# Expert tiles in two groups of batches, placed beside the attention's last and first slots

### What is the reference?

```python
def ffn(x):                                   # 16 heads of 8, latent 64, causal
    x = x + mla_attention(rmsnorm(x), ...)    # scores, softmax, values, Wo
    n = rmsnorm(x)
    top = argmax(n @ gate_w.T + gate_b)       # 4 experts, hidden 512
    return x + W2[top] @ relu(W1[top] @ n + b1[top]) + b2[top]

x = L0_attn_x                                 # (16, 512, 128) f32
x = x + 0.5 * ffn(layernorm(x))
x = x + mla_attention_with_rope(layernorm(x))
x = x + 0.5 * ffn(layernorm(x))
```

### What does the change do?

The 16 batches are sorted in two groups of 8, each with its own regions in `sorted_dram` and its own plan of 19 tiles, so that a stage has 38 tiles where it had 35. The plan and the clearing of the first group move into the step of batch 15 of the attention; those of the second group stand at tile 8 and at tiles 9 to 16. The tiles begin at slot 8 of the drain: two slots of the drain follow each of the first 13 tiles, on every engine. In e1, from tile 21 on, three slots of a2's prologue follow each tile (54 of its 60 slots); the other 6 follow after the last tile. GpSimd stores the results of a tile one iteration behind its matmuls, as before. Up, transpose and down now have one PSUM buffer each, all within the two `ps_scores`. Weights and rows are loaded two tiles ahead. The making of `wexp_dram` is spread over 8 steps of a1. The diff, cut to its core:

```diff
-CAP = B * T + ROWS
+GROUPS = 2
+GROUP = B // GROUPS
+CAP = GROUP * T + ROWS
 CAP_TILES = CAP // ROWS
-TILES = B * T // ROWS + E - 1
-SORTED = E * CAP
+TILES = GROUP * T // ROWS + E - 1
+STAGE = GROUPS * TILES
+SORTED = GROUPS * E * CAP
+LOADED_AHEAD = 2
+DRAIN_FROM = 8
+DRAIN_SLOTS, AHEAD_SLOTS = 2, 3
+AHEAD_FROM = TILES + 2
+PLAN_STEP, PLAN_SLOT, TAILS_SLOT = B - 1, 4, 8
+PLAN_TILE, TAILS_TILE, FOLD_TILE = 8, 9, 15
+WEIGHTS_SLOT = 4
...
-WEXP_AT = 1, 2, 3, B - 1
+WEXP_AT = 1, 2, 3, 4, 5, 6, 7, 8
...
-        ps_turned = [ps_pv, ps_mix]
+        ps_up, ps_turned, ps_down = ps_scores[0], ps_scores[1][:, 0:ROWS], ps_scores[1][:, T:T + TB * D]
...
+        def after_drain(eng, s):
+
+            before = s["before"]["before"]
+            for done, each in (("q_saved", STORE), ("k_saved", STORE), ("st_ready", NCH), ("pv_ready", 3 * QUADS), ("mT_ready", 2), ("mT_taken", 2),
+                               ("m_in0", STORE), ("m_in1", STORE), ("v_taken", 1), ("rank_link", RANK_LINKS), ("n2_ready", 1)):
+                eng.wait_ge(before[done], each * (before["first"] + B))
...
+        def slots_between(s, step, first, last):
+
+            for at in range(first, last):
+                t, slot = divmod(at, SLOTS)
+                step(s["first"] + t, t % 2, [slot])
+
+        def attention_steps(s, step):
+
+            slots_between(s, step, s["first_at"] + SLOTS * s["ahead"], SLOTS * B + DRAIN_FROM)
+
+        def drain_beside(s, step, i):
+
+            attn = s["before"]
+            at = SLOTS * B + DRAIN_FROM + DRAIN_SLOTS * i
+            if i >= 0:
+                slots_between(attn, step, at, min(at + DRAIN_SLOTS, SLOTS * (B - 1) + attn["last_at"] + 1))
+
+        def prologue_beside(s, step, i):
+
+            at = s["first_at"] + AHEAD_SLOTS * (i - AHEAD_FROM)
+            if i >= AHEAD_FROM:
+                slots_between(s, step, at, min(at + AHEAD_SLOTS, 0))
+
+        def rest_of_attention(eng, s, step, after, after_step):
+
+            ahead = STAGE + 1 - AHEAD_FROM
+            slots_between(s, step, min(s["first_at"] + AHEAD_SLOTS * ahead, 0), 0)
             begin(eng, s)
-            for t in range(start, stop):
-                if after is None or t < stop - AHEAD:
-                    step(t, t % 2)
-                    continue
-                if t == stop - AHEAD:
+            stop = SLOTS * (B - 1) + s["last_at"] + 1
+            stop += -stop % SLOTS
+            for at in range(0, stop):
+                if at == stop - SLOTS * AHEAD:
                     begin_ahead(eng, after)
-                for slot in range(SLOTS):
-                    step(t, t % 2, [slot])
-                    step_ahead(after, after_step, t - (stop - AHEAD), [slot])
+                slots_between(s, step, at, at + 1)
+                if at >= stop - SLOTS * AHEAD:
+                    n = at - stop + SLOTS * AHEAD + after["first_at"]
+                    slots_between(after, after_step, n, n + 1)
...
+        def sp_experts(sp, s, drain, prologue):
...
+            def load_tile(i):
+
+                g, j = divmod(i, TILES)
+                n = s["stage"] * STAGE + i
+                attn = s["before"]
+                if j == 0:
+                    wait_alone(sp, attn["scattered"], STORE * NT * (attn["first"] + GROUP * (g + 1)), spare)
+                    wait_alone(sp, wexp_made, STORE * WEXP_DMAS, spare)
+                    wait_alone(sp, tails_set, (s["stage"] * GROUPS + g + 1) * STORE * E * TB, spare)
+                    wait_alone(sp, s["plan_link"], (s["stage"] * GROUPS + g + 1) * PLAN_LINKS, spare)
+                row = sp.value_load(plan[g][0:1, 0, j:j + 1], min_val=0, max_val=LAST_TILE)
+                if n >= TOKBUFS:
+                    wait_alone(sp, s["y_ready"], 2 * (n - TOKBUFS + 1), spare)
+                sp.dma_start(tok[n % TOKBUFS][:, :, :], place_of(row)).then_inc(s[f"tok_in{n % TOKBUFS}"], 16)
+                e = sp.value_load(plan[g][0:1, 1, j:j + 1], min_val=0, max_val=E - 1)
+                if i == 0:
+                    wait_alone(sp, attn["pv_ready"], 3 * (QUADS * (attn["first"] + B - 1) + 3), spare)
+                if n >= WBUFS:
+                    wait_alone(sp, s["y_ready"], 2 * (n - WBUFS + 1), spare)
+                sp.dma_start(wexp[n % WBUFS], wexp_dram[bass.ds(e, 1), :, :].rearrange("o p c -> p (o c)"))\
+                    .then_inc(s[f"w_in{n % WBUFS}"], 16)
+
+            for i in range(LOADED_AHEAD):
+                load_tile(i)
+            for i in range(0, STAGE + 1):
+                if i + LOADED_AHEAD < STAGE:
+                    load_tile(i + LOADED_AHEAD)
+                drain_beside(s, drain, i)
+                if prologue:
+                    if i == AHEAD_FROM:
+                        tiles_stored(sp, s, 1)
+                        after_drain(sp, a2)
+                    prologue_beside(a2, prologue, i)
...
+            def clear_tail(s, g, n):
+
+                if n == 0:
+                    wait_alone(pool, exp_sems["plan_link"], (s["first"] // B * GROUPS + g) * PLAN_LINKS + 1, spare)
+                e, i = divmod(n, TB)
+                pool.indirect_dma_start(sorted_dram, bass.IndirectOffsetOnAxis(tail[:, e, i:i + 1], 0), nothing[:, :], None)\
+                    .then_inc(tails_set, 16)
...
+                    if s["ffn"] and t - s["first"] == PLAN_STEP and TAILS_SLOT <= slot < TAILS_SLOT + E * TB:
+                        clear_tail(s, 0, slot - TAILS_SLOT)
...
+        def pool_experts(pool, s, drain, prologue):
+
             rows = s["dst"].rearrange("b t d -> (b t) d")
+            for i in range(0, STAGE + 1):
+                if i >= 1:
+                    n = s["stage"] * STAGE + i - 1
+                    wait_alone(pool, s["y_ready"], 2 * (n + 1), spare)
+                    for k in range(TB):
+                        pool.indirect_dma_start(rows, bass.IndirectOffsetOnAxis(targets[n % YBUFS][:, k:k + 1], 0),
+                                                yexp[n % YBUFS][:, k, :], None, bounds_check=B * T - 1, oob_is_err=False)\
+                            .then_inc(s[f"y_out{n % YBUFS}"], 16)
+                drain_beside(s, drain, i)
+                if TAILS_TILE <= i < TAILS_TILE + E * TB:
+                    s["before"]["clear_tail"](s["before"], 1, i - TAILS_TILE)
+                if prologue:
+                    if i == AHEAD_FROM:
+                        after_drain(pool, a2)
+                    prologue_beside(a2, prologue, i)
...
+            act.wait_ge(s["before"]["pv_ready"], 3 * QUADS * (s["before"]["first"] + B))
+            for i in range(-1, STAGE + 1):
+                n = first + i
+                if 0 <= i < STAGE:
+                    name = f"w_in{n % WBUFS}"
+                    act.wait_ge(s[name], STORE * (n // WBUFS + 1))
+                    if n >= 2:
+                        act.wait_ge(s["down_ready"], n - 1)
                     for m in range(HK):
                         if m % 2 == 0:
+                            act.wait_ge(s["up_ready"], HK * n + m + 2)
+                        act.activation(hidden[n % 2][:, m, :], ps_up[:, m * ROWS:(m + 1) * ROWS], ACT.Relu,
+                                       bias=wexp[n % WBUFS][:, B1_AT + m:B1_AT + m + 1]).then_inc(s["relu_done"], 1)
+                if i + 1 < STAGE:
+                    turn(n + 1)
+                drain_beside(s, drain, i)
+                if prologue:
+                    if i == AHEAD_FROM:
+                        after_drain(act, a2)
+                    prologue_beside(a2, prologue, i)
...
+        def pe_experts(pe, s, drain, prologue):
+            first = s["stage"] * STAGE
+
+            def turn(n):
+                name = f"tok_in{n % TOKBUFS}"
+                pe.wait_ge(s[name], STORE * (n // TOKBUFS + 1))
+                if n >= 1:
+                    pe.wait_ge(s["tT_taken"], n)
                 for i in range(TB):
+                    last = pe.transpose(ps_turned[:, i * P:(i + 1) * P], tok[n % TOKBUFS][:, i, 0:D], ident)
                 last.then_inc(s["tT_ready"], 1)
 
+            def up(n):
+                name = f"w_in{n % WBUFS}"
+                pe.wait_ge(s[name], STORE * (n // WBUFS + 1))
+                pe.wait_ge(s["tT_taken"], n + 1)
+                if n >= 1:
+                    pe.wait_ge(s["relu_done"], HK * n)
                 for m in range(HK):
+                    pe.matmul(ps_up[:, m * ROWS:(m + 1) * ROWS], wexp[n % WBUFS][:, W1_AT + m * P:W1_AT + (m + 1) * P],
+                              turned[n % TURNED], start=True, stop=True).then_inc(s["up_ready"], 1)
+
+            def down(n):
+                if n >= 1:
+                    pe.wait_ge(s["tile_link"], 2 * (n - 1) + 1)
                 for i in range(TB):
                     for k in range(HK):
                         if i == 0:
+                            pe.wait_ge(s["relu_done"], HK * n + k + 1)
+                        last = pe.matmul(ps_down[:, i * D:(i + 1) * D], hidden[n % 2][:, k, i * P:(i + 1) * P],
```

(109 more changed lines are left out.)

199 lines of the change are left out of this document (54 added, 145 removed).

### What does the profiler show before the change?

The page is one execution under the profiler, slowest core; times in us unless marked ns, Lnnn a source line. Parts: engine busy times, 40 slices in busy tenths (PEclk is TensorE's granted clock), DMA queues, the critical chain, the costliest instruction groups (busy, mean ns, idle before and its releaser), DMA issues. The chain is left out here.

```text
span 2768.4 us, 59333 instructions
## 1 busy us (share of the span) xinstructions
PE 2373.1 (86%) x18207; PEld 1302.6 (47%) x18207; DVE 1801.2 (65%) x7878; ACT 1679.5 (61%) x2766; POOL 1758.0 (64%) x2114
## 2 busy tenths in 40 slices
PE   1589999999966957999999999958999999999497
PEld 1234444444436833454544545433444444444387
DVE  2668888888832217776767677637888888886122
ACT  1267877787753423655656565535777777777243
POOL 7478989889543444444545443266889898884344
PEclk9999999999988977999999999977999999999699
DMA  2234334243316846465655646223343433431385
GB/s 71 68 78 104 83 93 103 80 106 89 80 37 199 241 116 146 106 137 114 128 123 112 129 110 134 47 62 73 80 104 81 104 94 82 107 86 46 105 245 180
DMA packets 229165, 296.52 MB, mean 107 GB/s; under 512 B 25220, under 2 KB 193611, under 8 KB 219632
## 3 DMA queue, kind: packets, MB, share of 16 engines
q1 hardware_dynamic: 217024, 264.45, 40.3%
q0 software_dynamic: 11392, 27.36, 2.9%
q10 hardware_dynamic: 432, 0.92, 0.1%
HBM read 211.03 MB, written 83.97 MB: 107 GB/s over the span
## 5 line engine op out<-in xcount | busy, mean ns | idle before, releaser
L1420 DVE CUSTOM_DVE_ANT_0 masked<-ps_max,con 128x512 bf16<-128x512 f32 (+3 forms) x3072 | 1395.9, 487 | 470.2 <-PE ps_max L1152 447.7
L822 ACT ACTIVATE probs<-ps_scores 128x1024 f32<-128x1024 f32 x960 | 972.7, 1019 | 407.9 <-PE ps_scores L1137 233.7
L1152 PE MATMUL ps_max<-kstack,qstack 112*128 112x512 bf16 (+3 forms) x3072 | 782.3, 310 | 68.9 <-DVE mx L1420 61.4
L619 POOL TENSOR_SCALAR_AFFINE_SELECT probs<-probs 128x512 f32<-128x512 f32 x768 | 477.6, 637 | 443.7 <-ACT probs L822 442.2
L1134 PE MATMUL ps_scores<-qstack,kstack 113*128 113x512 bf16 (+3 forms) x3072 | 671.1, 300 | 66.5 <-ACT probs L822 45.3
L1174 PE MATMUL ps_pv<-probs,vones 128*18 128x512 f32 (+3 forms) x6144 | 527.9, 439 | 4.4 <-POOL probs L619 4.4
L1152 PEld LDWEIGHTS ps_max<-kstack,qstack 112*128 112x128 bf16 x3072 | 260.9, 100 | 546.9 <-DVE mx L1420 401.3
L1134 PEld LDWEIGHTS ps_scores<-qstack,kstack 113*128 113x128 bf16 x3072 | 279.1, 98 | 218.4 <-ACT probs L822 48.1
L1137 PE MATMUL ps_scores<-qrope,krope 128*128 128x512 bf16 (+3 forms) x1024 | 271.9, 300 | 0.0
L1420 DVE DVE_READ_ACCUMULATOR2_ANT mx<- 128x1 f32 x3072 | 252.1, 82 | 0.0
L1174 PEld LDWEIGHTS ps_pv<-probs,vones 128*18 128x18 f32 x6144 | 123.1, 96 | 232.9 <-issue 199.9
(11 more groups left out here) (158 smaller groups left out, 3010.7 us busy)
## 6 DMA issues: line engine op xcount, KB each, us to landing
probs<-wexp_dram SPq DMA_DIRECT2D x70, 578.0 KB
kstack<-k_dram SPq DMA_DIRECT2D x576, 64.0 KB
q_dram<-qparts SPq DMA_DIRECT2D x48, 384.0 KB, 2.6
k_dram<-kparts SPq DMA_DIRECT2D x48, 384.0 KB, 2.5
qstack<-q_dram SPq DMA_DIRECT2D x96, 192.0 KB
tok<-sorted_dram SPq DMA_DIRECT2D x70, 257.0 KB, 3.1
qstack<-r_dram SPq DMA_DIRECT2D x64, 256.0 KB
kstack<-r_dram SPq DMA_DIRECT2D x64, 256.0 KB
```

The costliest lines, as they stand in the source:

```text
L619: last = pool.affine_select(out=v, in_=v, compare_op=ALU.is_ge, fill=0.0, base=0, pattern=[[0, 4], [1, P]], channel_multiplier=-1)
L822: act.activation(probs[quad % 2][:, piece, :], ps_scores[c % 2][:, :], ACT.Exp, scale=s["scale"])\
L1152: last = pe.matmul(ps[:, k * width:(k + 1) * width], qstack[par][0:s["krows"], h + k, i * P:(i + 1) * P], kstack[par][0:s["krows"], h + k, ...
L1420: last = dve.tensor_tensor_reduce(masked[n % 2][:, k * width:(k + 1) * width], ps_max[n % 2][:, k * width:(k + 1) * width], const("mask")[ ...
```

### How fast was the old version?

| what | value |
|---|---|
| median of 3 runs (2768.31 to 2781.01) | 2768.58 us |
| the profiled execution, its time and its span | 2770.16 us, 2768.4 us |
| mean granted clock of TensorE, as a share of full speed | 0.952 |
| busy: TensorE, VectorE, ScalarE, GpSimd | 86%, 65%, 61%, 64% |
| DMA: moved, mean rate over the span | 296.52 MB, 107 GB/s |
| first plan on VectorE | 830.17 to 835.15 us |
| first clearing of tails on GpSimd, 8 indirect DMAs of 0.96 to 1.03 us | 831.34 to 841.23 us |
| first normalised input of a2 reaches TensorE | 1010.33 us |
| first tile of e1, first tile of e2 on TensorE | 847.27 us, 2609.54 us |

### Faster or slower?

New time over old: 0.987, so faster.

The changed kernel takes 2739.94 us, the median of 4 runs (2734.45 to 2744.29), beside 2771.54 us for the kernel before: a ratio of 0.987, 95% interval 0.9851 to 0.9889 (the quotient of the two medians is 0.9886). The profiled execution is the 2734.45 us one, the fastest of the four, with a span of 2732.7 us, 35.7 us less than the span before.

The account below looks back on a forecast made before the run. TensorE was taken to bound the tiles, with waits as holes around them. A gain of 64 us at e1 and 10 at e2, less 8 given back in batch 15, made 66 us less: 2703 us, range 2664 to 2742.

Parts of the forecast that it names:

- e1: From the first attention's last output to the next attention's first scores: 269 us becomes 205, a gain of 64.
- e2: Last expert tiles: the 36 us hole goes, three tiles cost 13, filling and second plan 8, drain links 5; gain 10.
- The attention stages: In batch 15: a plan of 5 us on VectorE and 10 us of clearing on GpSimd, together perhaps 8 given back.
- The prologue beside the tiles: In e1: 18 tiles wait an estimated 1.5 us each for prologue links, 28 us, plus 12 for six slots left over.
- The drain beside the tiles: Tiles start at about 810 us; in e2 the drain's links among the tiles cost 5 us.
- The pace of the tiles: In e1: 38 tiles at 4.2 us each, 160 us.
- The second group: In e1: 5 us for its plan, on VectorE inside a tile, and for the wait on its tails.
- The extra three tiles: In e2: three tiles more cost 13 us.

### Why the direction was right and the gain half of what was forecast

The kernel runs attention a1, the expert tiles e1, attentions a2 and a3, and the expert tiles e2. The change lays the drain (the last steps of the attention before) and, in e1, the prologue (the next attention's steps ahead of its first scores) beside the tiles.

The kernel became 36 us faster by the ratio (0.987) and 32 by the medians; 66 was forecast, 2703 us, and 2740 lies near the top of the range of 2664 to 2742. So direction and range held, and the sum did not: one large term failed, and two edits that belong to the gain were left out of it. That the time lies inside the range is luck: with one of those two edits taken out the ratio is 0.9917, which would be 2746 to 2748 us, above the range.

By stretches of the two profiles: from the last attention output of a1 to the first scores of a2, 64 us less was forecast and 21.6 came. From the last attention output of a3 to the end, 10 was forecast and 18.3 came. The attention stages were to give back 8 and gave back 4, and they hold about 11 us of an edit that was not in the sum. In the first of these stretches the 19 tiles of the first group, with the wait for the second, were forecast at 85 us (19 times 4.2, and 5) and took 92.5. From there to the first scores 120 us were forecast (19 times 4.2, 28 and 12), and it took 155.4: that is where the gain was lost.

**The prologue beside the tiles: the step that failed.** The forecast was that 18 tiles would wait 1.5 us each for the prologue's links (its steps that wait for another engine's result), 28 us, and that 12 us of prologue would be left over behind the tiles, so that 45 of the prologue's 85 us would be hidden. With the whole prologue put back behind the tiles the kernel was at 0.9907 instead of 0.987, and the stretch from tile 19 to a2's first scores took 156.9 us instead of 155.4: 0 to about 10 us hidden where 45 were forecast. From the first matmuls of tile 19 to the end of the last tile's lie 137.5 us; 19 tiles at the undisturbed 3.74 us would be 71. The rest is waits of 30 us, matmuls of the prologue, and the clock. TensorE stands 4 to 5 us at a link, the granted clock falls from 1.00 to 0.50, and the next eight up matmuls take 3.62 us instead of 1.89, so a wait is paid again behind it. (The Trainium skill, "TensorE: Matmul & The Clock Gate", Part 1, names two levels for this gate, 1.2 and 2.4 GHz; the trace agrees, with 3.62 and 1.89 us for the same matmuls at 0.50 and 1.00.) The two stretches behind the wait of 4.99 us that ends at 934.93 us, in the changed kernel (the clock is the third figure from the end):

```profile
935.90:939.20 3.30, 3.30 (x9) 2.52 (x9) 0.00 (x0) 1.44 (x3) 1.22 (x2) 0.50 0.16 52
942.60:944.40 1.80, 1.80 (x11) 1.54 (x10) 0.52 (x3) 1.61 (x4) 0.39 (x1) 1.00 0.11 10
```

Over the whole stretch beside the tiles, 903 to 1040 us, the mean clock was 0.85.

**What made the waits.** Every stream is in order, and the tile's work stood ahead of the prologue's in each iteration. GpSimd first issued tile 22's two stores, began with the input's normalisation at 930.44 and ended at 934.87, while TensorE was through with its tile at 929.9. Changing only GpSimd's order, prologue slots ahead of the stores, took 11 us off the kernel (ratio 0.983, interval 0.979 to 0.9869), 13.4 us off that stage in the profile, and cut TensorE's waits for this input from 9.3 to 2.4 us with the same work left. So the order of the streams, not throughput, cost those 11 us. The waits of 10 us for VectorE's row maxima stayed. With the 12 slots that hold the maxima put behind the tiles, the median moved by 2 us and the ratio from 0.987 to 0.9895, so at most some 7 us of them were hidden; that the two phases run one after the other there fits this but is not shown apart.

**The drain beside the tiles.** Forecast: the tiles start at once behind the attention's last output, and the drain's links cost 5 us in e2. The tiles did start at once. Put ahead of the tiles again, the drain cost 8 us by the medians and 15 by the ratios (0.9926), for both stages.

**The pace of the tiles.** The forecast took 4.2 us, the mean of the kernel before. Undisturbed tiles took 3.74, on one PSUM buffer where there were two. The kernel before had tiles 3.74 us apart too; its mean was raised by its first tile and by waits for weights, 8.6 us in e1 (846 to 996 us), where the changed kernel has 0.7 in e1 and none in e2:

```profile
PE ps_scores L1222 <- DMA probs<-wexp_dram: 8.6, 12, 3.6
```

Part of that is the order of the loads, weights ahead of rows: alone in the kernel before, that gave 12 us (0.9957). In `load_tile` the rows stand first, but the weights of a tile wait for one tile more than its rows do (four buffers of weights, five of rows), so a tile's weights are issued together with, and ahead of, the rows of the next tile. It was in the diff and not in the sum. The loads issued two tiles ahead and the single PSUM buffers weren't tried apart. Issue times in e2, before (rows first) and after (weights first):

```profile
2661.33 0.34 SPq L578 DMA_DIRECT2D tok<-sorted_dram  x1
2662.64 0.34 SPq L587 DMA_DIRECT2D probs<-wexp_dram  x1
```
```profile
2662.56 0.34 SPq L611 DMA_DIRECT2D probs<-wexp_dram  x1
2663.73 0.34 SPq L605 DMA_DIRECT2D tok<-sorted_dram  x1
```

**The making of `wexp_dram`, the experts' weights in DRAM, spread over eight steps.** The forecast gave it no term. It keeps two 512 KB copies from standing together ahead of the keys' store and the row of maxima: TensorE's wait for that row fell from 11.3 to 1.5 us, and the first batch was done 10.9 us earlier. With that edit alone taken out of the changed kernel it lost 13 us by the ratios (0.9917) and 9 by the medians, and a1 ended 10.1 us later in the profile. Put into the kernel before, together with the loads' order, it gave nothing beyond that order (0.9954 beside 0.9957), though the first batch came 11.8 us early there too and a1 ended 11.0 us early in the one execution that was profiled, the fastest of nine; that contradiction stays open.

**The second group.** The forecast took 5 us per stage for its plan and the wait for its tails. TensorE waited 6.86 and 7.95 us for its first rows, with half-clock matmuls behind each. What held them in e1 is the clearing: the eight clears of the second group go one per tile from tile 9 on, GpSimd issues the last at 895.95 us, and the queue that loads the rows waits 12.0 us for it, until 899.7:

```profile
895.95 0.96 POOL L647 DMA_INDIRECT sorted_dram<-nothing,tail  x1 [0.30 <-issue]
```
```profile
SPq L188 <- DMA sorted_dram<-nothing,tail: 12.0, 1, 12.0
```

The extra three tiles cost 11 us per stage, an estimate from 3.74 us each. In batch 15 the first group's plan and clearing cost 7 us in each of a1 and a3 (29.1 us became 36.5 and 35.9 between the gate matmuls of batches 13 and 14), 14 where the forecast had 8. It shows in every variant: from a2's first scores to a3's last attention output the kernels with this plan in batch 15 took 1498 to 1506 us and those with the plan behind the drain 1493 to 1494. Clears stand in GpSimd's stream among the selections that TensorE needs. The timeline of GpSimd in the changed kernel, and TensorE's wait that ends with the selection:

```profile
2537.02 1.04 POOL L647 DMA_INDIRECT sorted_dram<-nothing,tail  x1 [0.19 <-issue]
2538.36 0.96 POOL L711 DMA_INDIRECT sorted_dram<-rowbuf,slots_out  x1 [0.30 <-issue]
2539.34 1.23 POOL L666 TENSOR_SCALAR_AFFINE_SELECT probs<-probs 128x512 f32<-128x512 f32 x2
```
```profile
2540.63 1.60 PE L1233 MATMUL ps_pv<-probs,vones 128*18 128x384 f32 x16 [3.97 <-POOL probs L666]
```

**The main cause, outright.** Most of the gain doesn't come from placing drain and prologue beside the tiles. With nothing beside them the changed kernel still gained 0.81% (22 us, 23 by the medians) of its 1.3% (36 us, 32 by the medians). Placing the two phases beside the tiles, which the change is about, brought the last 14 us by the ratios, 9 by the medians, since the prologue hid at most 10 us of the 45 that were forecast. The 22 us are the loads' order (12 us alone in the kernel before), the spread copies and the two groups together, and how they divide isn't settled. The early plan brings the first tile 25 to 26 us forward per stage, and tiles, hand-over and batch 15 take most of it back. Counted with the two small edits as measured together in the kernel before (13 us), the groups net some 10 us; counted with the 13 us that the spread copies were worth in the changed kernel, they net nothing. The interval of each ratio is about 0.2% to either side, so each of these parts is known to some 8 us.

### What carries over to other kernels?

Two phases laid beside each other in in-order streams save only what no engine has to wait for: for each link ask on which side of the other phase's work it stands in its stream, and put the work that another engine waits for ahead of stores that nobody waits for. A short wait of TensorE is dear beyond its length when the clock falls with it. Read the small edits of a large diff as terms of their own: the order of two loads alone was worth 12 us in the kernel before, about as much as placing two phases beside the tiles brought.

### What did the runs show of the hardware?

- Two 512 KB copies from DRAM to DRAM issued in one step stretched a 384 KB store behind them from 3.1 to 13.9 us to landing, medians of three (14.0 in the changed kernel with the two copies together again).
- With the same code up to that point, the first two tiles' up matmuls took 3.75 us in some profiled executions and 1.97 in another: with the prologue behind the tiles, the clock stood at full from 803.92 us on. The stretch up to tile 19 was 86.7 us there and 92.5 us in the changed kernel. So a difference of 5 us between single profiles of this kernel can come from this alone.
